# Layernorm and residual rows loaded through GpSimd's queue in a two-block transformer kernel

## The diff under test

The 32 loads of layernorm rows (all four layernorms over the 512 tokens) and the 16 loads of residual rows of the two context attentions are issued by GpSimd in place of SP. The waits ahead of each load move with it. The residual loads of self-attention and of the MLP stay with SP.

```diff
@@ class Norm
-    def sync(self, e, sp, b):
-        sp.wait_ge(*self.turned(b * KC - 1))
-        if self.source_ready:
-            sp.wait_ge(*self.source_ready(b))
-        e.dma_start(self.k.norm_x[:], self.source[b].rearrange("(t p) d -> p t d", p=P)).then_inc(self.loaded.sem, 16)
-        for _ in range(self.STEPS):
-            yield
...
     def gpsimd(self, e, pool, b):
         k = self.k
+        pool.wait_ge(*self.turned(b * KC - 1))
+        if self.source_ready:
+            pool.wait_ge(*self.source_ready(b))
+        e.dma_start(k.norm_x[:], self.source[b].rearrange("(t p) d -> p t d", p=P)).then_inc(self.loaded.sem, 16)
         for _ in range(1 + NT):
             yield
         pool.wait_ge(*self.aggregated(b * NT + NT - 1))
@@ class CrossAttention, sync
-        def load_base(b):
-            if b > 0:
-                sp.wait_ge(*self.x_stored(b - 1))
-            else:
-                for done in self.freed_x:
-                    sp.wait_ge(*done)
-            e.dma_start(k.x[:], self.x_in[b].rearrange("(t p) d -> p t d", p=P)).then_inc(self.x_loaded.sem, 16)
@@ class CrossAttention, gpsimd
+        def load_base(b):
+            if b > 0:
+                pool.wait_ge(*self.x_stored(b - 1))
+            else:
+                for done in self.freed_x:
+                    pool.wait_ge(*done)
+            e.dma_start(k.x[:], self.x_in[b].rearrange("(t p) d -> p t d", p=P)).then_inc(self.x_loaded.sem, 16)
```

More of the change, by code:

```diff
@@ L932, in __init__ @@
         self.heads_lo = c("vector_heads_lo", n)
-        self.x_loaded, self.x_stored = c("dma_x_rows", B, 16), c("dma_x_out", B, 16)
+        self.x_loaded, self.x_stored = c("dma_x_rows_by_pool", B, 16), c("dma_x_out", B, 16)
         self.based, self.projected = c("pool_residual_bases", B * NT), c("tensor_projections", B * NT)
@@ L1117, in project @@
             yield
-        return ContextSteps(lambda p: self.w.stage(e, sp, p + Weights.AHEAD), load_keys, load_values, load_base,
-                            fetch=fetch, turn=lambda b: self.norm.sync(e, sp, b), query=query, max_rows=max_rows,
+        return ContextSteps(lambda p: self.w.stage(e, sp, p + Weights.AHEAD), load_keys, load_values,
+                            fetch=fetch, query=query, max_rows=max_rows,
                             project=project)
@@ L1130, in add_base @@
                 e.tensor_tensor(k.x[:, t, :], k.x[:, t, :], self.bias_tile[:], ALU.add).then_inc(self.based.sem, 1)
-        return ContextSteps(add_base=add_base, turn=lambda b: self.norm.gpsimd(e, pool, b))
+        return ContextSteps(load_base=load_base, add_base=add_base, turn=lambda b: self.norm.gpsimd(e, pool, b))
     def vector(self, e, dve):
@@ L1457, in value @@
             e.dma_start(k.v_self[b, t * P:(t + 1) * P, :], self.v[i % 3][:]).then_inc(self.v_stored.sem(i), 16)
-        return QkvSteps(begin, lambda p: self.w.stage(e, sp, p + Weights.AHEAD), lambda b: self.norm.sync(e, sp, b), product, value)
+        return QkvSteps(begin, lambda p: self.w.stage(e, sp, p + Weights.AHEAD), product=product, value=value)
     def gpsimd(self, e, pool):
@@ L2048, in residual @@
             e.dma_start(k.out[b].rearrange("(t p) d -> p t d", p=P), k.x[:]).then_inc(self.x_stored.sem, 16)
-        return MlpSteps(lambda p: self.w.stage(e, sp, p + Weights.AHEAD), lambda b: self.norm.sync(e, sp, b), load,
+        return MlpSteps(lambda p: self.w.stage(e, sp, p + Weights.AHEAD), load=load,
                         residual=residual)
```

## The program it belongs to

```python
def L0(x_q, x_kv, t_vec, ...):                     # first context attention
    xq  = ada_ln(x_q,  t_vec, Wss_q,  bss_q)
    xkv = ada_ln(x_kv, t_vec, Wss_kv, bss_kv)
    out = attention(xq @ Wq + bq, xkv @ Wkv + bkv)
    return x_q + (out @ Wp + bp)

def L1(x, c, context, ...):
    shift_a, scale_a, gate_a, shift_m, scale_m, gate_m = split(silu(c) @ W_mod + b_mod)
    qkv = modulate(ln(x), shift_a, scale_a) @ W_qkv + b_qkv
    x = x + gate_a * (self_attention(qkv) @ W_proj + b_proj)
    x = x + (attention(ln(x) @ W_qc + b_qc, ln(context) @ W_kvc + b_kvc) @ W_cproj + b_cproj)
    h = gelu(modulate(ln(x), shift_m, scale_m) @ W_mlp1 + b_mlp1)
    return x + gate_m * (h @ W_mlp2 + b_mlp2)

return L1(L0(x, ctx, cond), cond, ctx)
```

## Where the time went without the edit

| | |
|---|---|
| time, median of 3 runs | 2688.05 us (2682.69 to 2695.44) |
| the profiled execution's own time, and its span | 2690.8 us, 2688.9 us |
| TensorE busy | 2475.8 us (92%) |
| VectorE, ScalarE, GpSimd busy | 1384.7, 1028.0, 575.8 us |
| granted TensorE clock, mean | 0.939 |
| loads of layernorm rows on SP's queue | 24 + 8 of 1 MB, median 7.3 and 8.3 us to land |
| VectorE idle until layernorm rows landed | 45.1 us in 18 waits and 1.9 us in 3 |
| first layernorm load: issued by SP; first statistics of it | 40.1 us; 53.80 us |
| GpSimd's stores of the first context's keys, and its first store of values | 33.92 to 52.72 us; 53.44 us |

### Its profile

How to read it: one execution, slowest core, us unless ns; L and a number is a source line. 1 busy time by engine, 2 the same in 40 slices (tenths; PEclk the granted TensorE clock), 3 DMA queues, 4 the chain that set the end, 5 groups by cost and what they waited for, 6 DMA issues and landing times. The chain is left out here.

```text
span 2688.9 us, 32715 instructions
## 1 busy us (share of the span) xinstructions
PE 2475.8 (92%) x12304; PEld 1733.0 (64%) x12304; DVE 1384.7 (51%) x2467; ACT 1028.0 (38%) x1831; POOL 575.8 (21%) x321
## 2 busy tenths in 40 slices
PE   6689899899998889999998889998999999999998
PEld 5576666568886344444444466665578888888887
DVE  4446655554445777777777556564543222222221
ACT  2524443342331455555554334333433222333231
POOL 2001111110000356666665401110110000000100
PEclk9778989899998899999999979998899999999999
DMA  6476676555556455555463477556352011101110
GB/s 225 127 191 184 192 215 178 154 164 181 183 184 181 115 129 127 150 131 131 119 152 91 140 177 204 158 163 163 105 168 75 0 56 55 55 8 48 55 40 16
DMA packets 242795, 349.15 MB, mean 130 GB/s; under 512 B 42499, under 2 KB 90715, under 8 KB 242638
## 3 DMA queue, kind: packets, MB, share of 16 engines
q1 hardware_dynamic: 241470, 343.21, 45.2%
q0 software_dynamic: 1168, 3.85, 0.4%
HBM read 228.73 MB, written 116.69 MB: 128 GB/s over the span
## 5 line engine op out<-in xcount | busy, mean ns | idle before, releaser
L1750 DVE TENSOR_REDUCE negated_max<-banks 128x1 f32<-128x512 f32 x512 | 331.4, 676 | 143.6 <-PE banks L1815 143.4
L1914 ACT ACTIVATE self_exponentials<-banks 128x512 f32<-128x512 f32 x512 | 286.6, 594 | 283.8 <-PE banks L1836 125.3
L1716 POOL TENSOR_TENSOR self_exponentials<-self_exponentials,self_exponentials 128x2048 f32<-128x2048 f32 x64 | 302.4, 4726 | 231.8 <-ACT self_exponentials L1914 231.8
L2115 PE MATMUL banks<-mlp_w_down_hi,out_parts 128*128 128x512 f32 x1024 | 333.7, 389 | 0.1
L2071 DVE TENSOR_TENSOR out_parts<-wide,out_parts 128x512 fp32r<-128x512 f32 x128 | 92.3, 721 | 372.3 <-ACT out_parts L2144 372.3
L1836 PE MATMUL banks<-self_query_stack,self_key_stack 98*128 98x512 f32 x512 | 235.8, 462 | 29.6 <-ACT self_exponentials L1914 23.1
L2134 ACT ACTIVATE wide<-banks,bias_columns 128x512 f32<-128x512 f32 x128 | 88.3, 690 | 427.3 <-PE banks L390 427.3
L1836 PEld LDWEIGHTS banks<-self_query_stack,self_key_stack 98*128 98x128 f32 x512 | 98.1, 192 | 218.5 <-ACT self_exponentials L1914 175.8
L1815 PE MATMUL banks<-self_key_stack,self_query_stack 96*128 96x512 f32 x512 | 207.6, 412 | 16.3 <-DMA self_key_stack<-k_parts_self 7.9
L334 POOL TENSOR_SCALAR norm_rstd<-norm_mean_var 128x4 f32<-128x4 f32 x32 | 8.7, 272 | 981.6 <-DVE norm_mean_var L313 981.4
L2115 PEld LDWEIGHTS banks<-mlp_w_down_hi,out_parts 128*128 128x128 f32 x1024 | 192.2, 188 | 40.4 <-DVE x_rows L1210 0.5
(11 more groups left out here) (201 smaller groups left out, 5405.0 us busy)
## 6 DMA issues: line engine op xcount, KB each, us to landing
L_query_stack<-q_parts_L SPq DMA_DIRECT2D x96, 256.0 KB, 5.8
x<-x_rows SPq DMA_DIRECT2D x24, 1024.0 KB, 4.9
norm_x<-x SPq DMA_DIRECT2D x24, 1024.0 KB, 7.3
self_query_stack<-q_parts_self SPq DMA_DIRECT2D x96, 256.0 KB, 4.0
self_key_stack<-k_parts_self SPq DMA_DIRECT2D x96, 256.0 KB, 6.2
x_rows<-x SPq DMA_DIRECT2D x24, 1024.0 KB, 5.9
cross_query_stack<-q_parts_cross SPq DMA_DIRECT2D x96, 256.0 KB, 5.7
q_parts_L<-out_parts SPq DMA_DIRECT2D x32, 512.0 KB, 3.2
```

The source lines that it names most:

```text
L1716: e.tensor_tensor(self.p[kt - 1][:], self.p[kt - 1][:], self.p[kt][:], ALU.add).then_inc(self.paired.sem, 1)
L1750: e.tensor_reduce(k.nm[n % 2][:, h * NT + t:h * NT + t + 1], k.bank[:, self.max_banks.of["max", i], :], AX_X, ALU.max, negate=True).then_i ...
L1914: e.activation(self.p[kt][:, h, :], k.bank[:, self.scores.of["score", i], :], ACT.Exp, scale=SCALE).then_inc(self.exp.sem, 1)
L2115: mm = e.matmul(bank, l, w, start=j == 0 and q == 0, stop=j == JC - 1 and q == 2)
```

## Expected

The prediction took TensorE, busy 92% of the span, to bound the kernel. It summed 2688 + 28 (stack delays) + 4 (start) - 5 (projection stage) = 2715 us, range 2682 to 2750.

## Timing with the edit

Slower: a run takes 1.7% more time than it did.

The kernel takes 2738.6 us (median of 4 runs, 2722.02 to 2746.8) against 2690.7 us before in the same comparison: a ratio of 1.0173, 95% interval 1.0132 to 1.0214. It is slower by 48 us. The profiled execution spans 2738.1 us, 49.2 more than before, at a mean granted clock of 0.926.

What follows compares the result with a forecast made beforehand.

Steps and rivals of the forecast that it cites:

- The layernorm rows overtake the query stack: Context attentions: layernorm rows leave some six microseconds earlier, in a second queue, ahead of the query stack TensorE waits for.
- Two microseconds for each of 14 batches, 28 in all: Context attentions: the stack lands at least 1.4 us later, plus 0.6 for residual rows; over 14 batches 28 us slower.
- the 1.4 us that did not fit into the idle share of four microseconds: A 1 MB load takes 2.8 us; the engines' spare third from 1710 to 1714 holds 1.4, so the stack lands later.
- 0.6 us for the residual's rows: Context attentions: residual rows no longer queue behind the query stack, which adds 0.6 us to its delay.
- The lowered clock is already paid: Context attentions: the lowered clock after a stack wait (0.73 in the slice) already occurs in most batches; nothing added.
- Four microseconds at the start: Kernel start: GpSimd reaches the first layernorm load at 53.4 instead of 40.1; 8.3 us to land, half hidden, adds 4 us.
- Five microseconds back in the projection stage: Projection stage: it should hide its earlier loads; of TensorE's 13.1 us waits for normalised rows, 5 us are taken back.
- The way to the faster side: Early load fits idle transfer share; twelve stack waits shrink by half of 36.5 us, giving 2670 us; faster by over 0.5%: 0.18.

## Review

### Why the prediction was right, and where it was wrong

The main cause is the departure time of six layernorm loads, three in each context attention. Moved to GpSimd, they no longer wait behind SP's other commands and leave as soon as their buffer is free, within 1 us of a 1 MB store that they had followed by 6.3 us before. The transfer engines are then full (a share of 0.99 over the 17 us from one such store), and in the second attention the query stack, on which TensorE depends, lands some 6 us later. Delaying these six loads to their old time, with all 48 loads still on GpSimd, brought the kernel from 2738.6 us back to 2692.16 (1.0007 of before, interval 0.9991 to 1.0022). Issuing six such loads early on SP's own queue, with none on GpSimd, cost 1.0113 (1.0066 to 1.016).

The traces of the kernel with early and with delayed loads are 45.8 us apart: 21.9 us in three batches of the second attention, 13.0 in three of the first, and 11.1 before the first of the six loads left, in a part where both programs are the same. Nine of these 11.1 us are work at a lower clock, and none of them is the six loads' doing; how much of such a part the medians hold no run shows.

The forecast was 2715 us, slower by 27; measured were 2738.6 us, slower by 48.

- **The layernorm rows overtake the query stack: right.** They leave ahead of it, and in the second attention TensorE's wait for the stack in such a batch grew from 3.5 to 9.5 us. The Trainium skill, page "DMA: Bandwidth & Descriptors", section "Issuing engines are not separate DMA queues", says that transfers run on the same 16 transfer engines and interleave whichever engine issued them. The trace agrees: in twelve microseconds of such a batch the shares of the two queues, 59.2% and 46.7%, fill the engines that SP's queue alone filled before (107.7%).
- **Two microseconds for each of 14 batches, 28 in all: the sum came near by luck, both factors were wrong.** Only three batches per attention have the three large transfers together (store, layernorm load, residual load); these six lost 33.5 us, and the batches behind them kept their time. In the second attention the three lost 22.9 us, 7.6 each: 19.1 of it is idle TensorE (31.3 us against 12.2), 3.8 is longer busy time. In the first they lost 10.6. The price per load had been taken as the 1.4 us that did not fit into the idle share of four microseconds; the stack came some 6 us later.
- **0.6 us for the residual's rows: too small.** They were expected to share a little with the stack. They left 1.8 us behind its first command, while it was still under way, and moved beside it: in twelve microseconds 2.08 MB of layernorm and residual rows moved on GpSimd's queue and 1.22 MB on SP's. Alone on GpSimd the residual loads cost nothing that can be told from noise (1.0022, 0.9997 to 1.0047), the layernorm loads alone 1.0103 (1.0072 to 1.0135); both together 1.0173 (1.0132 to 1.0214). In these total times the excess over the sum is not clear of the intervals. It is plainer in the three batches of the second attention, in one trace of each: 157.3 us before, 157.5 with the residual loads alone, 171.4 with the layernorm loads alone, 180.2 with both.
- **The lowered clock is already paid: this is the step that failed most.** TensorE was busy 25.9 us longer for the same matmuls, over half of the 49.2 us between the traces. In the first attention, from the first to the fourth store, it idled 13.2 us against 13.1, but its busy time rose from 143.5 to 154.0 us, at a granted clock of 0.87 against 0.93; with the clock at full or at half speed, these means come to about 43 us at half speed against 22. The three kernels with early loads (the change, the layernorm loads alone on GpSimd, and six loads early on SP) had 0.86 to 0.88 there. The kernel before, the residual loads alone and the change with six loads delayed had 0.91 to 0.96. But the kernel that held both loads until the stack had landed had 0.87 as well, though its layernorm rows left 12 to 13 us after the store; so early loads are not the only way to the lower clock. Another 9 us came ahead of the first store. The last stretch up to it took 63 us at 0.95 before, 72 us at 0.76 after, 64 us at 0.92 with only the layernorm loads on GpSimd, and 63 us at 0.95 with six loads delayed, in a program that is the same up to there. So that part is not tied to those loads, and the same program can take either time. Why the clock falls further, or comes back later, although the waits are in sum no longer is not settled.
- **Four microseconds at the start: seen in the trace; whether the result holds them is open.** The first load left at 50.4 us in place of 40.1, VectorE waited 6.1 us for it, and TensorE's first transposes of its rows began 3.8 us late (71.8 us in place of 68.1). In the kernel with six loads delayed, which keeps this late load, they began 1.9 us late (70.0), and its interval reaches from 2.4 us below to 5.9 us above the time of before.
- **Five microseconds back in the projection stage: did not come.** VectorE's waits for layernorm rows fell from 47.0 to 12.4 us over the whole kernel, yet the stretch that holds projection and self-attention shortened by 0.6 us of 956.8: TensorE had not been waiting for those rows. Of its 13.1 us of waits for normalised rows before, 8.3 lay in the first 130 us and none in that stretch.
- **The way to the faster side**, an early load that fits into idle transfer time, asked for a free engine; the share in slices of four microseconds was 0.67 to 1.12 from the store until the stack landed.

### What to carry to other kernels

A load's place in a busy issuing queue was here also its priority. When it moves to an idle engine, ask when it will now leave and what is in flight at that moment; a load that nobody waits for yet can go ahead of one that stops the kernel. If the earlier departure hurts, a wait on a transfer that is already counted, here the landed store, puts it back; here that left no cost that can be told from noise (1.0007, 0.9991 to 1.0022). And a difference between two traces can hold a part that no edit made: here 11.1 us came in a stretch where both programs were the same, at granted clocks of 0.76 and 0.95 in its last part.

### What the runs showed of the hardware

The two queues did not share by bytes. Four microseconds in which both had work, after the change, 1698 to 1702 (packets, MB, share):

```profile
q0 software_dynamic: 200, 0.77, 64.8%
q1 hardware_dynamic: 258, 0.42, 38.9%
```

The counts are nearer to each other than the bytes, since the packets of GpSimd's loads are larger: 0.77 MB in 200 packets against 0.42 MB in 258, so GpSimd's queue got almost two thirds of the bytes. With 48 loads moved, the page's count for SP's queue fell by 25344 packets, 528 a load, and that of GpSimd's queue grew by 13056, 272 a load: for 1 MB that is about 2 KB a packet from SP's queue and about 4 KB from GpSimd's. The Trainium skill, page "DMA: Bandwidth & Descriptors", section "Queues, rings and completion order", says that a transfer engine takes the queues that have work in turn, packet by packet. The counts above, 200 and 258, are in keeping with that; the order of single packets no run shows. Nor does any run show that this share cost anything by itself: with loads on GpSimd that leave behind the stack the time is that of before.

In one trace the granted clock stayed at half speed for 40 us in which TensorE was idle for 0.5 us; in a kernel whose program is the same up to there it was back after about 7 us.
